# A spiking attention rewritten: scores of several heads side by side, the image mask inside the products, sums computed with features as rows

### What is the reference?

```python
    def _L1_attn_ref(x, W, b, bn_gamma, bn_beta, bn_mean, bn_var):
        TAU = 2.0
        BN_EPS = 1e-05
        SG_ALPHA = 2.0
        def spike(u):
            return (u >= 0).astype(u.dtype)
        def lif(x, v_th):
            return spike(x / TAU - v_th)
        def bn_eval(x, gamma, beta, mean, var):
            inv = gamma / jnp.sqrt(var + BN_EPS)
            return x * inv + (beta - mean * inv)
        B, N, D = x.shape
        H = 12
        Hd = D // H
        scale = Hd ** (-0.125)
        def branch(inp, i, v_th=1.0):
            y = jnp.einsum('bnd,od->bno', inp, W[i]) + b[i]
            y = bn_eval(y, bn_gamma[i], bn_beta[i], bn_mean[i], bn_var[i])
            return lif(y, v_th)
        q = branch(x, 0)
        k = branch(x, 1)
        v = branch(x, 2)
        q = q.reshape(B, N, H, Hd).transpose(0, 2, 1, 3)
        k = k.reshape(B, N, H, Hd).transpose(0, 2, 1, 3)
        v = v.reshape(B, N, H, Hd).transpose(0, 2, 1, 3)
        attn = jnp.einsum('bhnd,bhmd->bhnm', q, k) * scale
        xa = jnp.einsum('bhnm,bhmd->bhnd', attn, v)
        xa = xa.transpose(0, 2, 1, 3).reshape(B, N, D)
        xa = lif(xa, 0.5)
        xa = branch(xa, 3)
        return xa
    ...
    h = _L0_tok_ref(x, L0_tok_W, L0_tok_b, L0_tok_pos_emb)
    h = jnp.concatenate([jnp.broadcast_to(cls_tok, (h.shape[0], 1, h.shape[2])), h], axis=1)
    h = h + _L0_attn_ref(_layernorm(h, axis=-1), L0_attn_proj, L0_attn_ln1_g, L0_attn_ln1_b, L0_attn_ln2_g, L0_attn_ln2_b, L0_attn_W1, L0_attn_b1, L0_attn_W2, L0_attn_b2)
    h = h + _L0_ffn_ref(_layernorm(h, axis=-1), L0_ffn_gate_w, L0_ffn_shared_gate, L0_ffn_shared_up, L0_ffn_shared_down, L0_ffn_routed_gate, L0_ffn_routed_up, L0_ffn_routed_down)
    h = h + _L1_attn_ref(_layernorm(h, axis=-1), L1_attn_W, L1_attn_b, L1_attn_bn_gamma, L1_attn_bn_beta, L1_attn_bn_mean, L1_attn_bn_var)
    h = h + _L1_ffn_ref(_layernorm(h, axis=-1), L1_ffn_Ws, L1_ffn_bs, L1_ffn_W1, L1_ffn_b1, L1_ffn_W2, L1_ffn_b2)
    return h
```

### What was edited?

The second attention is written anew, and some of its work moves to other engines. A matrix of 0 and 1 that says which tokens are of one image (`same`) and its 32-fold (`same_big`) are made by GpSimd early on; their product is added to the scores in PSUM, so that scores inside an image are 32 greater than the others, and the mask becomes a subtraction of 32 and a maximum with 0: on VectorE for one or two of the four groups of heads of a tile, on ScalarE (Relu with a bias) for the others. Score products of four heads, which use different rows of TensorE and different banks, follow each other directly. The products with the values take the value spikes as the stationary operand (32 columns, odd heads shifted by 16) and give features as rows, so that the threshold writes `xt` itself; the transposes of `xs` and ScalarE's copies are gone. Values and outputs are projected and read by parts, and tiles 0 and 1 go ahead: their output spikes, sums and norm stand between the masks of later tiles. The warming matmuls ahead of the common expert are dropped.

```diff
-WARM = (11, 1, 7, 6, 11)
+WARM = (11, 1, 7, 11)
...
 SCALE1 = float(HD) ** -0.125
+SAME = 32.0
+MASKS_BY_DVE = (1, 1, 2, 1, 1)
...
+        same = sb("same", [128, TT], BF16)
+        same_big = sb("same_big", [128, TT], BF16)
+        less_same = sb("less_same", [TT, 1])
+        v_spk = sb("v_spk", [TT, NT, HEADS, 32], BF16)
         zero_rows = sb("zero_rows", [128, 1, 9 * D])
         shared_base = place[0]
...
         qk_spk = sb("qk_spk", [128, 2, QK_CHUNKS, TX], BF16)
         bt1 = sb("bt1", [TT, NT, D])
         bt2 = sb("bt2", [TT, NT, D])
-        v_spk = sb("v_spk", [TT, NT, D], BF16)
         am1 = sb("am1", [TT, 2, 4, QK_CHUNKS, TT], BF16)
-        xs = sb("xs", [TT, NT, D])
         top_c = place[0]
         assert max(top_a, top_b, top_c) <= nc.sbuf_usable_end, (top_a, top_b, top_c, nc.sbuf_usable_end)
         PS = ctx.enter_context(nc.psum_tensor("PS", [128, 8, 512], F32))
         YB = 7
         CTX_BANKS = (4, 5, 0, 1, 2)
-        TURN_BANKS = (3, 4, 7, 0, 1)
+        TURN_BANKS = (3, 4, 7, 1, 2)
+        QK_BANKS = ((5, 6), (3, 4), (5, 6), (2, 7), (0, 1), (0, 1))
+        SCORE_BANKS = (3, 4, 5, 6)
+        XA_BANKS = (2, 7)
         GATE, UPB = (3, 5), (4, 6)
...
                                        ALU.subtract, ALU.mult)
             last.then_inc(x0_ready, 1)
+            c.link(g.memset(same[:, :], 0.0))
+            for base in (0, -32, -64, -96):
+                c.link(g.affine_select(out=chunk2(same[:, :], TOKENS), in_=chunk2(same[:, :], TOKENS),
+                                       compare_op=ALU.not_equal, fill=1.0, base=base,
+                                       pattern=[[-1, GROUP], [0, TOKENS]], channel_multiplier=1))
+            g.memset(less_same[:, :], -SAME)
+            g.memset(v_spk[:, :, :, :], 0.0)
+            g.tensor_scalar(same_big[:, :], same[:, :], SAME, None, ALU.mult).then_inc(same_ready, 1)
             def places(r, j, t):
                 return bass.IndirectOffsetOnAxis(ap=slot[0:rows_of(t), r, j, t:t + 1], axis=0)
...
             await_part(3, 0)
             pe.wait_ge(a1_in, 32)
-            for half in range(2):
-                if half:
-                    await_part(3, 1)
-                for j in range(QK_CHUNKS):
-                    n = QK_CHUNKS * half + j
-                    if n >= 2:
-                        pe.wait_ge(qk_spiked, 2 * n - 2)
-                    start, width = XT_BLOCKS[half]
-                    x = xt[:, :, start:start + width]
-                    o0, o1 = PS[:, 3 + n % 2 * 2, 0:width], PS[:, 4 + n % 2 * 2, 0:width]
-                    rem = slice(j * 128, (j + 1) * 128)
-                    mains = [(o, a_main[:, ch * 128:(ch + 1) * 128], x[:, 0, :])
-                             for o, ch in ((o0, 2 * j), (o1, 2 * j + 1))]
-                    two_parts(mains, [(o0, a_rem[0:D1, rem], x[0:D1, 1, :]), (o1, a_rem[D1:D0, rem], x[D1:D0, 1, :])])\
-                        .then_inc(qk_done, 1)
-                    if n == 1:
-                        part_to_features(3, 1)
-            pe.wait_ge(acc_read, 3)
-            def projected(which):
+            def spike_inputs(n):
+                half, j = n // QK_CHUNKS, n % QK_CHUNKS
+                start, width = XT_BLOCKS[half]
+                x = xt[:, :, start:start + width]
+                o0, o1 = (PS[:, bank, 0:width] for bank in QK_BANKS[n])
+                rem = slice(j * 128, (j + 1) * 128)
+                mains = [(o, a_main[:, ch * 128:(ch + 1) * 128], x[:, 0, :])
+                         for o, ch in ((o0, 2 * j), (o1, 2 * j + 1))]
+                two_parts(mains, [(o0, a_rem[0:D1, rem], x[0:D1, 1, :]), (o1, a_rem[D1:D0, rem], x[D1:D0, 1, :])])\
+                    .then_inc(qk_done, 1)
+            def projected(which, places, order):
                 at, atr = V_COL + which * D, V_COL // 2 + which * D
-                for t in range(NT):
-                    mm(acc(t), xt[:, 0, cols(t)], a_main[:, at:at + D], start=t % 2 == 0, stop=False,
+                tiled[0] = True
+                for t, (bank, first) in places.items():
+                    mm(PS[0:TT, bank, first:first + D], xt[:, 0, cols(t)], a_main[:, at:at + D], start=first == 0,
+                       stop=False, skip_group_check=True)
+                for t, half in order:
+                    (bank, first), rows_ = places[t], slice(D1 * half, D1 * half + D1)
+                    last = mm(PS[0:TT, bank, first:first + D], xt[rows_, 1, cols(t)], a_rem[rows_, atr:atr + D],
+                              start=False, stop=True, skip_group_check=True)
+                return last
+            def spike_scores(t):
+                for j in range(4):
+                    rows_ = slice(32 * j, 32 * j + 32)
+                    mm(PS[0:TT, SCORE_BANKS[j], 0:QK_CHUNKS * TT], same_big[rows_, :],
+                       same[rows_, :].unsqueeze(1).to_broadcast([32, QK_CHUNKS, TT]), start=True, stop=False,
                        skip_group_check=True)
-                for t, rows_ in ((0, slice(0, D1)), (2, slice(D1, D0)), (1, slice(0, D1)), (3, slice(D1, D0)),
-                                 (4, slice(0, D1))):
-                    last = mm(acc(t), xt[rows_, 1, cols(t)], a_rem[rows_, atr:atr + D], start=False, stop=True,
-                              skip_group_check=True)
-                return last
-            projected(0).then_inc(v_done, 1)
-            def spike_products(t):
-                for j in range(4):
-                    if t:
-                        pe.wait_ge(s_masked, 4 * (t - 1) + j + 1)
-                    for c in range(QK_CHUNKS):
-                        last = mm(PS[0:TT, 3 + j, c * TT:(c + 1) * TT], qk_spk[32 * j:32 * j + 32, 1, c, cols(t)],
-                                  qk_spk[32 * j:32 * j + 32, 0, c, cols(t)], start=True, stop=True,
+                for ch in range(QK_CHUNKS):
+                    for j in range(4):
+                        rows_ = slice(32 * j, 32 * j + 32)
+                        last = mm(PS[0:TT, SCORE_BANKS[j], ch * TT:(ch + 1) * TT], qk_spk[rows_, 1, ch, cols(t)],
+                                  qk_spk[rows_, 0, ch, cols(t)], start=False, stop=True, skip_group_check=True)
+                        if ch == QK_CHUNKS - 1:
+                            last.then_inc(s_done, 1)
+            def spike_sums(t):
+                pe.wait_ge(s_masked, 4 * t + 4)
+                v_cols = v_spk[:, t, :, :].rearrange("p h d -> p (h d)")
+                bank = XA_BANKS[t % 2]
+                for odd in range(2):
+                    for pair in range(HEADS // 2):
+                        head, group_, at = 2 * pair + odd, pair, 0
+                        if pair >= 4:
+                            group_, at = 2 * (t % 2) + pair - 4, TT
+                        first = 32 * head - HD * odd
+                        last = mm(PS[32 * group_:32 * group_ + 32, bank, at:at + TT], v_cols[:, first:first + 32],
+                                  am1[:, t % 2, head % 4, head // 4, :], start=not odd and pair < 4, stop=odd == 1,
                                   skip_group_check=True)
-                    last.then_inc(s_done, 1)
+                last.then_inc(xa_done, 1)
+            spike_inputs(0)
+            spike_inputs(1)
+            projected(0, {0: (0, 0), 1: (0, D)}, ((0, 0), (1, 0))).then_inc(v_done, 1)
+            part_to_features(3, 1)
+            pe.wait_ge(qk_spiked, 2)
+            spike_inputs(2)
+            await_part(3, 1)
+            spike_inputs(3)
+            pe.wait_ge(same_ready, 1)
+            pe.wait_ge(qk_spiked, 6)
+            spike_scores(0)
+            pe.wait_ge(v_read, 1)
+            spike_inputs(4)
+            pe.wait_ge(qk_spiked, 8)
+            projected(0, {2: (2, 0), 3: (2, D), 4: (7, 0)}, ((2, 0), (4, 1), (3, 0))).then_inc(v_done, 1)
+            pe.wait_ge(s_masked, 4)
+            spike_scores(1)
+            pe.wait_ge(qk_spiked, 10)
+            spike_inputs(5)
+            pe.wait_ge(v_read, 2)
+            pe.wait_ge(v_ready, 1)
+            spike_sums(0)
+            spike_sums(1)
             pe.wait_ge(qk_spiked, 12)
-            spike_products(0)
-            for t in range(NT):
-                if t < NT - 1:
-                    spike_products(t + 1)
-                if t == 0:
-                    pe.wait_ge(v_ready, 1)
-                pe.wait_ge(s_masked, 4 * t + 4)
-                for head in range(HEADS):
-                    last = mm(acc(t)[:, head * HD:(head + 1) * HD], am1[:, t % 2, head % 4, head // 4, :],
-                              v_spk[:, t, head * HD:(head + 1) * HD], start=True, stop=True, skip_group_check=True)
-                last.then_inc(xa_done, 1)
-            pe.wait_ge(xs_ready, 1)
-            for t in range(NT):
-                turn_tile(3 + t, 0, TT, xs[:, t, :], TT).then_inc(xst_done, 1)
-            pe.wait_ge(xst_ready, NT)
-            projected(1).then_inc(o_done, 1)
-            keep_warm(WARM[3], YB)
+            spike_scores(2)
```

(133 more changed lines are left out.)

### What does the profiler show before the change?

One profiled execution on the slowest core, in us unless ns is written; L12 is line 12 of the kernel. 1 busy time (PEld: TensorE's weight loads), 2 busy tenths in 40 slices (PEclk: granted clock), 3 DMA queues, 4 the chain that ended last, 5 costly groups with the idle time before them and its releaser, 6 DMA issues.

```text
span 352.2 us, 6481 instructions
## 1 busy us (share of the span) xinstructions
PE 318.3 (90%) x2704; PEld 269.3 (76%) x2704; DVE 136.0 (39%) x398; ACT 86.1 (24%) x193; POOL 59.0 (17%) x82
## 2 busy tenths in 40 slices
PE   8998988889999999999999999989778899999930
PEld 8986676759865988889988867955776678899920
DVE  0087366943472131252221124666927360311102
ACT  1013541263332011222222123010020730333300
POOL 7419000000027200032000027200000023000023
PEclk9999999999999999999999999999659899999985
DMA  7499999992502451555564442030000002577213
GB/s 223 150 406 373 424 422 414 425 398 86 203 10 63 130 209 36 214 195 208 213 215 150 150 161 66 20 137 0 2 0 0 2 10 73 191 260 273 76 33 85
DMA packets 15730, 59.06 MB, mean 168 GB/s; under 512 B 2970, under 2 KB 8488, under 8 KB 13142
## 3 DMA queue, kind: packets, MB, share of 16 engines
q1 hardware_dynamic: 12784, 54.50, 41.9%
q0 software_dynamic: 1920, 2.53, 2.8%
q10 hardware_dynamic: 998, 1.64, 1.3%
HBM read 38.48 MB, written 20.15 MB: 166 GB/s over the span
## 4 chain that ended last, share of the span: by engine, by line
PE 59%; issue 15%; DVE 11%; POOL 3%; ACT 2%; DMA 1%; POOLq 0%; DVEq 0%
PE PS L772 14%; PE PS L770 14%; PE PS L804 8%; PE PS L577 5%; PE PS L912 4%; PE PS L916 2%; PE PS L1059 2%; POOL xd L548 2%; PE PS L692 2%; PE PS L678 1%; DVE am L1429 1%; PE PS L681 1%; DVE stats L1291 1%; PE PS L711 1%; PE PS L1030 1%
## 5 line engine op out<-in xcount | busy, mean ns | idle before, releaser
L804 PE MATMUL PS<-ring,hid 128*119 128x192 f32 (+2 forms) x336 | 57.9, 329 | 0.0
L804 PEld LDWEIGHTS PS<-ring,hid 128*119 128x119 f32 (+2 forms) x336 | 53.1, 179 | 3.2 <-issue 1.2
L1491 DVE SCALAR_TENSOR_TENSOR hid<-PS,act_out 128x480 f32<-128x480 f32 (+2 forms) x34 | 20.1, 591 | 69.1 <-ACT act_out L1165 69.1
L548 POOL DMA_INDIRECT xd<-xn,slot x15 | 16.7, 1112 | 137.5 <-DVE slot L1571 133.5
L770 PE MATMUL PS<-xg,ring 128*128 128x160 f32 (+2 forms) x288 | 35.7, 293 | 1.4 <-DVE xg L1585 1.4
L1165 ACT ACTIVATE act_out<-PS 128x480 f32<-128x480 f32 (+2 forms) x34 | 17.7, 520 | 72.8 <-PE PS L772 72.7
L770 PEld LDWEIGHTS PS<-xg,ring 128*128 128x128 f32 (+1 forms) x288 | 32.5, 190 | 2.1 <-DVE xg L1585 2.1
L770 PE MATMUL PS<-xt,ring 128*128 128x238 f32 (+3 forms) x144 | 32.8, 406 | 1.3 <-ACT xt L1110 0.9
L1173 ACT ACTIVATE hid<-PS,ring 128x128 f32<-128x128 f32 (+2 forms) x72 | 23.5, 413 | 40.2 <-PE PS L772 40.2
L556 POOL DMA_INDIRECT yg<-yd,slot x15 | 16.7, 1113 | 97.2 <-SPq L464 47.4
L772 PE MATMUL PS<-xt,ring 64*128 64x238 f32 (+3 forms) x144 | 32.6, 432 | 0.0
(11 more groups left out here) (208 smaller groups left out, 397.4 us busy)
## 6 DMA issues: line engine op xcount, KB each, us to landing
ring<-in_sw SPq DMA_DIRECT2D x10, 1728.0 KB, 7.4
ring<-in_ge SPq DMA_DIRECT2D x10, 1155.0 KB, 5.6
xd<-zero_rows SPq DMA_DIRECT2D x1, 4320.0 KB, 44.2
yd<-zero_rows SPq DMA_DIRECT2D x1, 4320.0 KB, 46.2
xd<-zero_rows SPq DMA_DIRECT2D x1, 3840.0 KB, 25.5
yd<-zero_rows SPq DMA_DIRECT2D x1, 3840.0 KB, 34.5
patch_sb<-in_patches SPq DMA_DIRECT2D x6, 297.5 KB, 9.6
xe<-xd SPq DMA_DIRECT2D x8, 120.0 KB, 2.7
```

What stands on the lines that cost most here:

```text
L548: g.indirect_dma_start(out=xd[r][:, :], out_offset=places(r, j, t), in_=xn[0:rows_of(t), t, :], in_offset=None).then_inc(dispatched[r], 16)
L804: last = mm(out_ap, hid[:, hb, i, at:at + n], w[:, base + i * D:base + (i + 1) * D], start=start and i == 0, stop=i == FC - 1, skip_group_ ...
L1491: v.scalar_tensor_tensor(out=hid[:, u.index % 2, c_:c_ + u.chunks, 0:width], in0=chunk2(PS[:, UPB[pair], 0:u.chunks * width], width), scal ...
```

### How long did it take before?

| what | value |
|---|---|
| time, median of 3 runs | 356.44 us (356.0 to 356.58) |
| the profiled execution's own time | 353.95 us |
| its span | 352.2 us |
| TensorE busy (share, instructions) | 318.3 us (90%, 2704) |
| VectorE busy | 136.0 us (39%, 398) |
| ScalarE busy | 86.1 us (24%, 193) |
| GpSimd busy | 59.0 us (17%, 82) |

### What happened to the run time?

Faster: a run takes 3.4% less time than it did.

The changed kernel takes 344.22 us (343.42 to 344.79 in 4 runs) against 356.22 us before: a ratio of 0.9661, 95% interval 0.9636 to 0.9686. It is 12.0 us faster; 343.5 with a range of 340 to 348.5 was forecast. The trace of the kernel before is of an execution of 353.95 us, faster than all its other runs (354.71 to 357.13), at a mean granted clock of 0.960; of the 14 other runs whose clock is on record 13 had 0.951. So the two traces differ by 9.3 us in span (352.2 against 342.9), not by 12.0. At 0.960 the changed kernel ran in 344.30 us, so at equal clock it is 9.7 us faster; whether the change raises the clock of its other runs is not shown.

What follows compares the result with a forecast made beforehand. It took one chain swapping between TensorE and VectorE to bound the kernel there, with VectorE becoming the chain: 16 us less, minus 1 for hops and 2 for the clock, net 13, giving 343.5 us, range 340 to 348.5.

Steps and rivals of the forecast that it cites:

- the sum: Second attention: VectorE's queue from the stage's input to the last normalised tile, 27 us against 43.3, so 16 us less.
- the ten spike sums: Work added on VectorE in the second attention, estimated at 0.25 us each, 2.5 us in its queue.
- the masks as 9.1 us of the old chain: VectorE's twenty masks, 9.1 us, counted as removed from the chain: six stay on VectorE (2.7 us), fourteen go to ScalarE.
- the waits: Some 4 us of VectorE's waits for products, within the 27 us to the last normalised tile.
- VectorE becomes the chain: In the new second attention VectorE's queue sets the time, 27 us, and TensorE follows.
- 13 net: Gain forecast in us: 16 from VectorE's queue, with 1 given back for hops and 2 for the clock.
- the 3 us held back for hops and clock: Given back from the 16 us: 1 us of hops and 2 us for common experts starting at the low clock.
- The clock: More gaps and no warming matmuls: the common experts may start at the low level, 2 us more.
- VectorE's 6.83 us wait before the output: VectorE's idle time before the output, claimed filled since value spikes, output spikes and first norm no longer await all five tiles.
- The strongest way to slower: Mask products and scores don't overlap, at half clock, and VectorE waits for ScalarE: 3.5 us a tile, 358 us; slower 0.02.

### Why was the prediction right in its time, and wrong about what bounds the new stage?

**The main cause.** The second attention was one chain of small steps, and the change takes about a quarter of it away: 42.9 us from its first product to the first product of the next block became 32.1. All of it comes behind the query, key and value products, which take some 16 us in both kernels: from there to the next block it was 27.1 us (243.87 to 270.97) and is 15.9 (245.51 to 261.37). The chain of the kernel before shows what stood there, from the first product with the values on:

```profile
248.56 0.91 PE PS L1059 x12
249.47 1.38 PE PS L1045 x12
...
253.96 1.16 PE PS L1045 x11
255.11 2.64 PE PS L1059 x24
```

For 9.2 us it is TensorE alone, scores (L1045) and products with the values (L1059), almost all at half the clock (0.50 from 249.2 on). Scores, mask products and products with the values make up 9.5 us of the chain before and 1.8 us after; the transposes and the last copy behind them, 3.6 us, are gone. The products with the values, before and after (busy us, mean ns, idle time before):

```profile
L1059 PE MATMUL PS<-v_spk,am 119*119 119x16 bf16 x60 | 6.3, 241 | 2.0 <-DVE v_spk L1685 2.0
```

```profile
L1080 PE MATMUL PS<-am,v_spk 119*32 119x119 bf16 x60 | 2.1, 250 | 1.1 <-ACT am L1325 1.1
```

Their weight loads fell with them, from 5.9 to 1.3 us: 119 columns a load before, 32 after.

What the parts are worth: about half of the 12.0 us stays with the rewritten data path alone (sums that come out with features as rows, so that no transposes and copies stand before the output projection; values and sums read by parts; the mask added within the products): with all masks on VectorE, and the scores and outputs of tiles 0 and 1 put back behind the others', 349.90 us were left against 355.69 before. Two pieces of that path, put into the kernel before together, the dropped transposes and copies and the new shape of the products with the values, brought 3.4 us (352.67 us against 356.06), 1.9 of them in the stage; VectorE's masks, 8.4 us, became the chain in place of TensorE's products. So the two stood side by side, and shortening one bares the other. The other half, 5.7 us, goes with three parts together that overlap: fourteen of twenty masks on ScalarE (4.6 us; with all on VectorE it took 348.86 us), the scores of tiles 0 and 1 among the projections (3.0 us; with them behind all projections 347.23 us) and the early outputs (1 us at the most). What the new shape and the mask products are worth inside the changed kernel stays open, as no run undid them there.

**What the sum had right.** The forecast added up VectorE's queue. The work on VectorE from the stage's input to the last normalised tile was put at 23 us besides waits. Measured: 22.63 us busy in a stretch of 31.94 us. Masks were put at 2.7 us on VectorE and took 3.1; the ten spike sums were estimated at 0.25 us each and took 0.27.

**What was wrong: the masks as 9.1 us of the old chain.** The prediction took all twenty masks off the chain. They were busy time: the chain of the kernel before holds 1.6 us of them, and TensorE's products, which ran beside the rest, were not among what it removed.

**What was wrong: the waits.** "VectorE becomes the chain", with 4 us of waits, was the step of the sum that failed: VectorE was idle for 9.3 us of the 31.94. It waited 2.9 us for query and key products, 0.8 for values, 4.5 for the output projections and 0.5 for ScalarE's square roots. For the first 16 us of the stage TensorE is the chain: it runs from 229.4 to 245.5 without a pause, and VectorE follows. Only from 245.5 to 255.7 is most of the chain VectorE's, 7.1 us. The longest single wait, 3.93 us, is for the second output projection, which ran at the low clock. So the 16 us of the sum were 11.4 (43.34 less 31.94), with clock and hops inside, and the next block's first product came 10.7 us sooner after the stage's first; 13 net were forecast, and 12.0 came in the median time. That these lie so close is in part luck: the sum was 4.9 us too short at the last normalised tile (31.9, not 27), and the 3 us held back for hops and clock covered most of that; the two traced executions differ by 9.3 us only, at mean granted clocks of 0.960 before and 0.951 after.

**The clock: near in size, but the kernel before paid it too.** 2 us were held back for it. After the changed kernel's gaps TensorE was granted 0.50 from 252 on, and the last projection, the transposes and the first common products ran at that level. With 64 small products put into the gaps the granted clock stayed at 1.00 and the stage took 29.5 us instead of 32.1, so 2.6 us is its price there. The forecast had put it at the start of the common experts alone; the last projection in front of them paid as well (2.27 us for its first part, against 1.24 with the gaps filled). And it had booked it as a loss against the kernel before, which had as long a stretch of 0.50 itself, on its scores, sums and transposes (249.2 to 262.8 us; after the change 251.5 to 265.1). Filling the gaps brought the whole kernel only 0.5 us (343.75 us), inside the spread of the runs. The Trainium skill, in "TensorE: Matmul & The Clock Gate", section "HAM oscillation", says that a TensorE that idles between bursts of products loses its clock and works on at half rate; here the trace agrees (0.94, then 0.50, behind stretches that were busy for 2.79 and 2.37 of 4 us; the longest single pause in them was 1.63 us).

**Taking tiles ahead at the output was worth about 1 us at the most.** The prediction counted the end of VectorE's 6.83 us wait before the output as a gain of taking tiles 0 and 1 ahead. The wait did not go: 4.5 us were left, 0.5 for the first part and 3.9 for the second. And with those outputs put back behind all the sums the kernel took 345.26 us, 1.0 us more with overlapping intervals: in its trace the last projections then started 1.2 us earlier, which pays for nearly half of the 2.6 us that the late spikes and norm add behind them.

**The strongest way to slower did not come.** It needed mask products and scores that do not overlap and cost 3.5 us a tile. On the chain the four mask products of a tile took 0.30 us and its twelve score products 0.17 us at full clock, 0.56 and 0.34 us at the low level, so a tile's scores were far from that. By the timeline twelve score products of 0.21 us each are done within 0.33 us at full clock, and within 0.40 in the kernel before, where the three of one row group follow each other. The Trainium skill's page "TensorEngine Tiling (Array Packing)", section "Key Properties", says that tiles of the array work independently of each other; the 0.33 us for twelve products that use four row groups in turn agree with that. Its section "PSUM Bottleneck" advises to empty PSUM with ScalarE and VectorE together once the products are packed; the 4.6 us that all masks on VectorE cost agree.

### What carries over to other kernels?

Where a stage is a chain between two engines, count the waits of the new order for the engine that you make the chain, engine by engine and in time, as carefully as its work: here the work was right within 0.4 us (23 against 22.63) and the waits were less than half of what came (4 against 9.3). Give PSUM reads to the engine that sits idle, and produce a result in the layout that its reader wants. Take what leaves the chain from the chain of waits and not from busy time: 9.1 us of masks were busy, 1.6 us of them on the chain. Take a reordering apart before crediting it: the early scores brought 3 us, the early outputs 1 us at the most.

### What was not expected of the hardware?

Taking work out of TensorE made the products behind it slower: in the kernel before without its transposes the output projection took 5.75 us from its start to its end (260.23 to 265.98), where it had taken 3.04 (262.81 to 265.85); the granted clock was 0.50 from 260 to 264 in the one and 1.00 in the other, so 2.7 of the 3.0 us that the dropped transposes and copies saved came back as a low clock. Twelve products with the values took 1.37 us a tile at the low level with weights of 119 columns, and 0.58 with weights of 32 columns, though each then had 119 columns to multiply and not 16. And 64 products of no use, in gaps, made a stage 2.6 us shorter, of which the kernel's time showed 0.5.
